# Attention by head in 32-row tiles, with the squares carried to the mixing rows by DMA

### Which function is being tuned?

```python
qkv = (x @ qkv_w.T + qkv_b).reshape(Bs, Ns, 3, H, d).transpose(2, 0, 3, 1, 4)
q, k, v = (qkv[0], qkv[1], qkv[2])
qgr = jnp.linalg.qr(q, mode='reduced')[0]
kgr = jnp.linalg.qr(k, mode='reduced')[0]
dots = jnp.einsum('bhnd,bhmd->bhnm', qgr, kgr)
attn_g = dots * dots * grassman_scale
cat = jnp.concatenate([attn_g, attn_g], axis=1)
mixed = jnp.einsum('oc,bcnm->bonm', conv_w, cat) + conv_b[None, :, None, None]
attn = jax.nn.softmax(mixed, axis=-1)
out = jnp.einsum('bhnm,bhmd->bhnd', attn, v)
return out.transpose(0, 2, 1, 3).reshape(Bs, Ns, C) @ proj_w.T + proj_b
```

### What was edited?

The dots are made by head: each head's 16 channels sit at the start of one of four 32-row groups, heads on three banks, and a matmul contracts over the 16 rows of one head with 120 queries as its output rows, 24 matmuls for an image instead of 92. The heads go in four groups of three, one from each of three row groups; ScalarE squares a group's three banks in one instruction. The mixing needs rows ordered by query and head, so 24 SBUF-to-SBUF transfers an image, half issued by GpSimd and half by SyncE, carry the squares there, one image ahead. The six blocks are padded to 240 queries. The normalisation leaves GpSimd: the values get a column of ones, whose product is the row sum, and the weighed output is transposed, scaled by the inverse sum on VectorE, and transposed back ahead of the projection. The transposes now run one block behind the mixing, with two `prob` buffers instead of three. The diff, cut to its core:

```diff
 SUB = 5
+SLOTS = 12
 QN = 8 * SUB
-NQ = -(-N // QN)
...
+NQ = SLOTS // 2
+NPAD = NQ * QN
+HALF_N = N // 2
+ROWS_P = SLOTS * 2 * SUB
+GROUPS = 4
+PER_GROUP = H // GROUPS
...
+        def members(k):
+
+            return [(cc, k - (k > cc)) for cc in range(4) if cc != k]
+
+        def relay_views(b, k, slot, s):
+
+            cc, bank = members(k)[slot]
+            to = HALF_ROWS * s + SUB * HG * (cc // 2) + 2 * bank + cc % 2
+            return (by_query[b][to:to + HG * (SUB - 1) + 1:HG],
+                    by_head[k][SLOTS * SUB * s:SLOTS * SUB * (s + 1), slot, :])
+
+        def natural(base):
+
+            return view(base, [1, SLOTS], [ROWS_P, 2], [SLOTS, 2 * SUB])
...
+            def relay(i, b, k):
+                g = 2 * i + b
+                sp.wait_ge(squared, GROUPS * g + k + 1)
+                sp.sem_inc(sp_fence)
+                sp.wait_ge(mixed, atleast0(NQ * (g - 1)))
+                for slot in range(PER_GROUP):
+                    sp.dma_start(*relay_views(b, k, slot, 1)).then_inc(relayed_too[k], 16)
 
...
+            def relay(i, b, k):
+                g = 2 * i + b
+                pool.wait_ge(squared, GROUPS * g + k + 1)
+                pool.wait_ge(mixed, atleast0(NQ * (g - 1)))
                 pool.sem_inc(pool_fence)
...
+                for slot in range(PER_GROUP):
+                    pool.dma_start(*relay_views(b, k, slot, 0)).then_inc(relayed[k], 16)
...
             def image(i, b):
                 for q in range(NQ):
...
+                    if 1 <= q <= 4 and exists(*after(i, b)):
+                        relay(*after(i, b), q - 1)
+                    if q == 0:
                         widen(i, b)
+                    if q == 5 and exists(*after(i, b, 3)):
+                        blocks(*after(i, b, 3))
...
+            def on(i, b):
                 g = 2 * i + b
                 pe.wait_ge(qk_in[b], 16 * (i + 1))
                 pe.wait_ge(blocks_done, g + 1)
...
+                pe.wait_ge(squared, GROUPS * g)
+                pe.sem_inc(fence)
+                for t in range(2):
+                    for cc in range(4):
+                        for bank in range(3):
+                            rows = slice(QUAD * bank, QUAD * bank + QUAD)
+                            last = nc.tensor.matmul(dots_ps[QUAD * cc:QUAD * cc + QUAD, bank, N * t:N * t + N],
+                                                    rinv_wide[rows, 2 * t + cc // 2, cc % 2, :],
+                                                    qk_t[b][rows, 2 * t + cc // 2, :], start=True, stop=True)
+                last.then_inc(on_done, 1)
+
+            def dots(i, b, k):
+                g = 2 * i + b
+                pe.wait_ge(q_on_done, g + 1)
+                pe.wait_ge(squared, GROUPS * g + k)
+                pe.sem_inc(fence)
+                for t in range(2):
+                    for slot, (cc, bank) in enumerate(members(k)):
+                        rows = slice(QUAD * cc, QUAD * cc + HD)
+                        last = nc.tensor.matmul(dots_ps[0:ROWS_P, slot, N * t:N * t + N],
+                                                q_on[b][rows, bank, HALF_N * t:HALF_N * t + ROWS_P], k_on[b][rows, bank, :],
+                                                start=True, stop=True)
+                last.then_inc(dots_done, 1)
+
+            def mix(i, b, q):
...
+                if q == 0:
+                    for k in range(GROUPS):
+                        pe.wait_ge(relayed[k], 16 * PER_GROUP * (g + 1))
+                        pe.wait_ge(relayed_too[k], 16 * PER_GROUP * (g + 1))
                 pe.wait_ge(exp_done, 2 * n)
                 pe.sem_inc(fence)
                 for s in range(2):
                     for u in range(2):
...
+                        rows, to = HALF_ROWS * s, HALF_ROWS * u
+                        last = nc.tensor.matmul(mix_ps[s][to:to + HALF_ROWS, 0:2 * N], mix_w[rows:rows + HALF_ROWS, :],
+                                                by_query[b][rows:rows + HALF_ROWS, 2 * q + u, :], start=True, stop=True)
                 last.then_inc(mixed, 1)
...
             def turn(i, b, q):
                 n = number(i, b, q)
-                pe.wait_ge(normed, n + 1)
+                pe.wait_ge(exp_done, 2 * n + 2)
...
             def weigh(i, b, lo, hi):
@@ -1234,58 +1256,83 @@
...
+                    pe.wait_ge(res_done, g)
+                else:
+                    pe.wait_ge(raw_done, 2 * g + 1)
+                for r in range(lo, hi):
+                    for t, keys in tiles:
+                        for group in range(4):
+                            x, rows = 4 * r + group, QUAD * group
+                            last = nc.tensor.matmul(natural(out_ps[rows:rows + QUAD, NPAD * (r - lo):]),
+                                                    v32[b][0:keys, t, x, :], prob_t[b][0:keys, t, x, :],
+                                                    start=t == 0, stop=t == 1)
+                last.then_inc(weighed, 1)
+
+            def lay(i, b, t):
+                g = 2 * i + b
+                pe.wait_ge(raw_done, 2 * g + 2)
+                pe.wait_ge(scaled, 2 * g + t)
+                for r in range(3):
+                    last = nc.tensor.transpose(out_ps[0:ROWS_P, 128 * r:128 * r + 128],
+                                               o_raw[:, r, ROWS_P * t:ROWS_P * t + ROWS_P], ident[:])
+                last.then_inc(laid, 1)
+
+            def give_back(i, b):
+                g = 2 * i + b
+                pe.wait_ge(scaled, 2 * g + 2)
+                for c in range(2):
+                    for t in range(2):
+                        at = NPAD * c + ROWS_P * t
+                        last = nc.tensor.transpose(out_ps[0:C, at:at + ROWS_P], o_n[:, t, C * c:C * c + C],
+                                                   ident[0:ROWS_P, 0:ROWS_P])
+                last.then_inc(returned, 1)
...
+            def outputs(i, b, part):
+                if part == 0:
+                    weigh(i, b, 0, 2)
+                if part == 1:
+                    weigh(i, b, 2, 3)
+                if part in (2, 3):
+                    lay(i, b, part - 2)
+                if part == 4:
+                    give_back(i, b)
+                if part == 5:
+                    project(i, b)
 
             def image(i, b):
                 for q in range(NQ):
                     mix(i, b, q)
...
+                    if exists(*quad(i, b, q, -1)[:2]):
+                        turn(*quad(i, b, q, -1))
+                    if q == 0 and exists(*before(i, b, 2)):
+                        outputs(*before(i, b, 2), 5)
+                    if q > 0 and exists(*before(i, b)):
+                        outputs(*before(i, b), q - 1)
+                    if q < GROUPS and exists(*after(i, b)):
+                        dots(*after(i, b), q)
+                    if q == 4 and exists(*after(i, b, 2)):
+                        on(*after(i, b, 2))
+
+            on(0, 0)
+            for k in range(GROUPS):
+                dots(0, 0, k)
+            on(0, 1)
             attention_walk(pe, image)
             i = B // 2 - 1
...
+            def squares(i, b, k):
+                g = 2 * i + b
+                act.wait_ge(dots_done, GROUPS * g + k + 1)
+                act.wait_ge(relayed[k], 16 * PER_GROUP * g)
+                act.wait_ge(relayed_too[k], 16 * PER_GROUP * g)
+                nc.scalar.activation(by_head[k][:], dots_ps[0:ROWS_P, :, 0:2 * N], ACT.Square).then_inc(squared, 1)
 
             def exps(i, b, q):
                 n = number(i, b, q)
-                act.wait_ge(turned, atleast0(n - 2))
+                act.wait_ge(turned, atleast0(n - 1))
                 for s in range(2):
                     act.wait_ge(lows_done, 2 * n + s + 1)
                     for c in range(2):
-                        last = nc.scalar.activation(prob[q % 3][s][:, c, 0:N], mix_ps[s][:, N * c:N * c + N], ACT.Exp,
-                                                    scale=-1.0, bias=low[q % 2][:, s, c:c + 1],
-                                                    accum_out=total[q % 2][:, s, c:c + 1])
+                        last = nc.scalar.activation(prob[q % 2][s][:, c, 0:N], mix_ps[s][:, N * c:N * c + N], ACT.Exp,
+                                                    scale=-1.0, bias=low[q % 2][:, s, c:c + 1])
                     last.then_inc(exp_done, 1)
...
+            def raw(i, b, part):
+                g = 2 * i + b
+                lo, hi = ((0, 2), (2, 3))[part]
+                act.wait_ge(weighed, 2 * g + part + 1)
+                act.wait_ge(laid, 2 * g)
+                nc.scalar.activation(o_raw[:, lo:hi, :], view(out_ps[:], [NPAD, hi - lo], [1, NPAD]),
+                                     ACT.Copy).then_inc(raw_done, 1)
+
+            def channels(i, b):
+                g = 2 * i + b
+                act.wait_ge(returned, g + 1)
                 act.wait_ge(projected, g)
...
```

(159 more changed lines are left out.)

156 lines of the change are left out of this document (39 added, 117 removed).

### What does the profiler show before the change?

One profiled execution on the slowest core, in us unless ns is written; L12 is line 12 of the kernel. 1 busy time (PEld: TensorE's weight loads), 2 busy tenths in 40 slices (PEclk: granted clock), 3 DMA queues, 4 the chain that ended last, 5 costly groups with the idle time before them and its releaser, 6 DMA issues. The chain is left out here.

```text
span 3463.9 us, 96269 instructions
## 1 busy us (share of the span) xinstructions
PE 2915.4 (84%) x33544; PEld 1681.5 (49%) x33544; DVE 2456.3 (71%) x4907; ACT 1943.2 (56%) x5700; POOL 1401.2 (40%) x1738
## 2 busy tenths in 40 slices
PE   7888887599980089999999999999999999577776
PEld 3344443477760045555555555555555555354544
DVE  7999999344438756666666666666666666588888
ACT  5665565233330056666666666666666666477776
POOL 0000000000000168777777778777777777000000
PEclk9988888799995599999999999999999999698988
DMA  2222221244442011111111111111111110122222
GB/s 67 68 62 65 62 69 55 69 132 133 129 125 31 30 31 33 32 40 31 31 31 37 35 31 31 33 40 31 31 31 38 34 31 23 54 75 68 75 68 68
DMA packets 217386, 187.34 MB, mean 54 GB/s; under 512 B 96715, under 2 KB 179756, under 8 KB 217198
## 3 DMA queue, kind: packets, MB, share of 16 engines
q1 hardware_dynamic: 174110, 164.14, 16.9%
q10 hardware_dynamic: 40176, 11.21, 1.5%
q0 software_dynamic: 3040, 11.21, 0.8%
HBM read 114.51 MB, written 71.96 MB: 54 GB/s over the span
## 5 line engine op out<-in xcount | busy, mean ns | idle before, releaser
L1144 POOL TENSOR_SCALAR d_prob<-d_prob,d_inv 128x228 f32<-128x228 f32 x1536 | 1282.5, 852 | 364.8 <-DVE d_inv L1378 364.8
L1316 ACT ACTIVATE d_prob<-d_mix_ps,d_low 128x228 f32<-128x228 f32 x1536 | 671.5, 450 | 628.9 <-DVE d_low L1371 628.9
L1371 DVE TENSOR_REDUCE d_low<-d_mix_ps 128x2 f32<-128x456 f32 x768 | 450.1, 627 | 539.1 <-PE d_mix_ps L1210 539.1
L1197 PE MATMUL d_dots_ps<-d_k_on,d_spread 97*32 97x228 f32 x11776 | 648.3, 360 | 1.8 <-DVE d_spread L1362 1.8
L1197 PEld LDWEIGHTS d_dots_ps<-d_k_on,d_spread 97*32 97x32 f32 x11776 | 344.8, 110 | 413.3 <-issue 191.8
L1388 DVE COPY d_prob_t<-d_turn_ps 128x480 f32<-128x480 f32 (+1 forms) x768 | 449.5, 627 | 2.5 <-PE d_turn_ps L1226 2.5
L1210 PE MATMUL d_mix_ps<-d_square,d_mix_w 64*64 64x456 f32 (+1 forms) x3072 | 382.1, 552 | 1.9 <-issue 1.8
L1306 ACT ACTIVATE d_square<-d_dots_ps 128x456 f32<-128x456 f32 (+1 forms) x768 | 373.2, 552 | 4.8 <-PE d_dots_ps L1197 4.8
L1581 PE MATMUL e_hid_ps<-e_part,e_w1q 96*128 96x384 bf16 x1368 | 288.8, 358 | 84.6 <-DVE e_part L1734 84.6
L1316 ACT ACTIVATION_READ_ACCUMULATOR d_prob<-d_mix_ps,d_low 128x1 f32 x1536 | 313.3, 204 | 0.0
L1226 PEld LDWEIGHTS d_turn_ps<-d_ident,d_prob 60*128 60x128 f32 x5888 | 224.2, 138 | 166.5 <-issue 166.5
(11 more groups left out here) (162 smaller groups left out, 4176.0 us busy)
## 6 DMA issues: line engine op xcount, KB each, us to landing
s_qk_t<-b_qk_t SPq DMA_DIRECT2D x64, 342.0 KB, 3.0
d_qk_t<-s_qk_t SPq DMA_DIRECT2D x64, 342.0 KB, 3.6
a_window<-windows SPq DMA_DIRECT2D x49, 306.0 KB, 2.8
a_patch_t<-patches_t SPq DMA_DIRECT2D x49, 256.0 KB, 3.0
e_h<-s_h SPq DMA_DIRECT2D x38, 288.0 KB, 3.6
e_h_again<-s_h SPq DMA_DIRECT2D x38, 288.0 KB, 2.9
out<-e_res POOLq DMA_DIRECT2D x38, 288.0 KB, 3.2
b_h<-s_tokens SPq DMA_DIRECT2D x64, 96.0 KB
```

The source lines that it names most:

```text
L1144: last = nc.gpsimd.tensor_scalar(p, p, inv[q % 2][:, s, c:c + 1], None, ALU.mult)
L1197: last = nc.tensor.matmul(dots_ps[u][rows:rows + QUAD, N * c:N * c + N], spread[b][:, f, 8 * q + 4 * u + 2 * c + s, :], k_on[b][:, f, :], ...
L1316: last = nc.scalar.activation(prob[q % 3][s][:, c, 0:N], mix_ps[s][:, N * c:N * c + N], ACT.Exp, scale=-1.0, bias=low[q % 2][:, s, c:c + 1 ...
L1371: nc.vector.tensor_reduce(low[q % 2][:, s, :], mix_ps[s][:, 0:2 * N].rearrange("p (c n) -> p c n", c=2), AX_X, ALU.min).then_inc(lows_done, 1)
```

### What were the times without the change?

| what | before |
|---|---|
| median of 3 runs | 3460.34 us (3456.43 to 3464.86) |
| profiled execution: time, span | 3465.53 us, 3463.9 us |
| TensorE matmul busy (PE) | 2915.4 us, 84% of the span |
| VectorE (DVE) | 2456.3 us, 71% |
| ScalarE (ACT) | 1943.2 us, 56% |
| GpSimd (POOL) | 1401.2 us, 40% |
| DMA | 187.34 MB, mean 54 GB/s |

### What did the forecast say?

TensorE was taken to bound the attention. Its work falls to about 22.5 us an image, the image from 26.7 to about 24.6: 134 us gained in all, about 30 us lost at the ends, giving 3360 us, range 3250 to 3570.

### What happened to the run time?

Run time went up by 10.4%.

The change makes the kernel slower: 3814.98 us median (3813.04 to 3834.16, 4 runs) against 3460.16 us (4 runs); the ratio is 1.1037, 95% interval 1.0999 to 1.1075. The profiled execution took 3814.75 us, with a span of 3813.1 us.

The account below looks back on a forecast made before the run.

Parts of the forecast that it names:

- they cost about 9.4 us an image of DMA time, and should be hidden: The added SBUF-to-SBUF transfers, 168 MB priced at the main queue's rate, were to take 9.4 us an image without delaying it.
- The slower case: At image boundaries, six last transfers taking 10 us against 6 us of lead: 4 us waiting an image, about 3610 us; slower 0.35.
- The rest of the sum: Attention per image: TensorE's work about 22.5 us, about 24.6 us with blocks paying the longer of work and chain.
- TensorE's work: Matmul work in the attention, claimed to fall to about 22.5 us an image.
- The dots: Dot matmuls by head: 48 instructions an image at 80 ns, 3.8 us where they took 10.1 us.
- The first image and the end: Start and end of the run: about 30 us lost, as the first image's transfers overlap nothing.

### Why was the prediction wrong?

The main cause: each of the 24 transfers that carry an image's squares writes five destination rows, and SyncE's half of them therefore ran on five of the sixteen transfer engines: of the 201.6 us with pieces of them in flight, at most five were for 187.1 us, and in a stretch of the wait the DMA share was 0.33, five of sixteen being 0.31. They landed too late, and TensorE stood before the next image's first mixing for 450.9 us in all. With 60 destination rows, and the same transfers and bytes, that wait was 79.5 us and the kernel took 3331.8 us instead of 3815.0, faster than the 3460 us before. That kernel leaves out the reordering of the squares that the mixing needs, so it shows the cause and is no remedy. With 57 rows on SyncE's side, of which three pieces at most were in flight for 200 of 218.1 us, it took 4054.4 us, and with 55, where more than eleven were for only 1.8 of 175.0 us, 3323.7 us.

- **The step that failed: "they cost about 9.4 us an image of DMA time, and should be hidden".** The work came out near its size and was divided wrongly: by sixteen engines, where SyncE's transfers had five. The pieces counted between 1600 and 2000 us add up to 754.3 us for SyncE's transfers and 1168.8 us for GpSimd's. At 12.67 images (608 mixing instructions, 48 to an image) that is 152 us of engine time an image, 9.5 us if sixteen engines shared it. That this meets the forecast 9.4 is in part luck: one rate for all bytes makes both halves equal, and they were 59.5 us for SyncE's and 92.3 for GpSimd's. SyncE's 59.5 us lay on five engines: 11.9 us an image, to which come whatever pieces of GpSimd's transfers and of the loads fell on the same engines; no record tells which did. The window was open for only part of an image, from the first squares to the next mixing, and TensorE had 4.4 us of work left behind the last squares. Before the change the queue's 16.9% of sixteen engines said what the average transfer cost there, not how many engines the new ones would get; the five rows stood in the diff.
- **The slower case was named, and too mild.** The prediction's other side had the last six transfers take 10 us to issue and land, with 6 us of lead, which makes 4 us of waiting an image and 3610 us. From the last squares to the next mixing it was 11.4 us on average (9.6 and 13.7 at two boundaries read one by one), the lead was 4.4, and the wait 7.0 us an image. And a second cost came with it.
- **The clock was left out.** After a wait of 9.2 us without a matmul the granted clock was 0.51, the lower of its two levels, for the next 13.3 us, and eight mixing matmuls took 1.80 us instead of 1.00. Between 1400 and 2200 us the granted clock was 0.79, where it was 1.00 before and 0.92 with 60 destination rows. Of the 480.1 us that the 60 rows won between first and last mixing, 371.4 are the wait itself; 108.7 go with the clock, at which the matmuls' busy time fell from 2823.7 to 2690.2 us. With the clock down a shorter wait paid little: with GpSimd's half alone at 60 rows the wait fell by 173.8 us and the time by 77, for at a clock of 0.78 the matmuls' busy time rose to 2923.5 us. The clock's share was read from the traces and not tested by itself.
- **The rest of the sum held, in part by luck.** TensorE's work was forecast at about 22.5 us an image and the image at 24.6, at a clock of 1.00. With 60 rows, matmuls filled 735.21 of 800 us and the mixing's stretch was 1549.7 us, 24.2 us an image: 22.3 us of work, but at a mean clock of 0.92. In four images of that kernel in which the clock stayed at 1.00, the work was 20.4 us and the image 22.4 us. So the forecast had about 2 us too much for the work, which the clock that it left out made up. The dots were priced at 3.8 us an image and took 4.6 at the clock of the change, 0.79. The first image and the end were to cost about 30 us; the first mixing began 40.8 us later with five rows and 35.0 with 60, and 9.9 and 7.3 us came back behind the last one. The forecast of 3360 us is what the change would nearly have been with the transfers spread, not what it was.
- **What else could have caused it.** Volume and number of transfers were the same in the fast kernel with 60 rows. SyncE's store and loads put behind the transfers changed nothing (3837.0 us, wait 448.1 us). Spreading SyncE's half alone over 60 rows gave 3576.4 us and GpSimd's alone 3738.1 us, so both halves were late with five rows, SyncE's more. Crowding of the five rows is ruled out too: 57 rows are as spread as 55 and were the slowest, and a piece of SyncE's took 75 ns at the median with 5, 55, 57 and 60 rows alike.

### What carries over to other kernels?

Price a transfer by the engines that it will get, not by sixteen: look at the outer sizes of both sides and take their largest common divisor up to sixteen, which was 5, 3, 11 and 15 for the 5, 57, 55 and 60 rows tried here. Divide the time of the pieces by that number, and set it against the window between the source's end and the reader's start. A low average DMA share, 0.43 here, does not show that transfers are quick; read the share inside the wait (0.33 with 5 rows, 0.20 with 57), or count how many pieces are in flight. And a wait of TensorE costs more than its length wherever the clock falls behind it: here 9.2 us without a matmul were followed by 13.3 us at a granted clock of 0.51.

### What was not expected of the hardware?

- Two rows more can cost 731 us: with 57 destination rows on SyncE's side the kernel took 4054.4 us and with 55 rows 3323.7, with 4% more bytes on that side.
- GpSimd's queue cut its five-row transfers into other pieces than SyncE's: 5472 bytes in 385 ns on average, 14.2 bytes per ns, against SyncE's 1824 bytes in 85 ns, 21.3 bytes per ns. Up to sixteen of them were in flight at once, and more than five for 104.6 of 198.8 us, so successive transfers of GpSimd did not all lie on the same five engines; spreading them still mattered: beside a SyncE half with 60 rows it took the wait from 189.9 to 79.5 us.
- The clock was low even where waits were short. With SyncE's half alone at 60 rows the wait was 189.9 us over 64 images, 3.0 us each, and the granted clock between 1400 and 2200 us was 0.81, hardly above the change's 0.79; with both halves, 1.2 us each, it was 0.92.
